# Down product of both quads of a tile as seven half-size products in place of eight, and the gate's function by ScalarE's table

## The diff under test

The down product of a tile, z (512 tokens x 512 features) times the weights (512 features x 512 outputs), is now also made of seven half-size products. For each of the two quads (a = 0, 1) a product is 6 matmuls of 256 columns, so a tile has 84 of them in place of 48 of 512 columns. The products are split in `down_begin` (the last two of the tile before and the first two of this one, 24 matmuls) after the tile's second gate_up, and `down_rest` (60 matmuls) after the next tile's first. As in gate_up, ScalarE copies partial sums between banks, three times a tile. GpSimd makes four sums of blocks of z per quad, and sums of the down weights. The gate's function is one ScalarE instruction, Gelu_apprx_tanh, per half quad, in place of Square and Tanh with three VectorE instructions between and behind them. z is split in 3 pieces of 256 and one block of 1024 elements per quad. x is updated by five instructions a tile in place of four. The buffers are rearranged and the down weights and scales are rolled by half on the host.

```diff
+            def down(bank, par, a, zblk, wblk, start=False):
+                for q in range(2):
+                    zhi, zlo = (z_blocks(a, s_, zblk, zblk + 1)[:, q * P:(q + 1) * P] for s_ in range(2))
+                    whi, wlo = (dn_blocks(par, a, s_, wblk, wblk + 1) for s_ in range(2))
+                    out_ = B[bank][:, q * HD2:(q + 1) * HD2]
+                    for k, (z, w) in enumerate(((zhi, whi), (zhi, wlo), (zlo, whi))):
+                        ins = T_.matmul(out_, z, w, start=start and q == 0 and k == 0, stop=False, skip_group_check=True)
+                return ins
+            def down_begin(t, par, last_par=None):
+                if last_par is not None:
+                    down(5, last_par, 1, ZS4, D22).then_inc(d_c12, 1)
+                    down(6, last_par, 1, Z22, DT4).then_inc(d_c21, 1)
+                pe.wait_ge(zlo_done, t * 2 + 1)
+                if last_par is not None:
+                    pe.wait_ge(x_c11, t)
+                down(4, par, 0, Z11, D11, start=True)
+                if last_par is not None:
+                    pe.wait_ge(x_w, t)
+                down(7, par, 0, ZS1, DT1, start=True)
+            def down_rest(t, par):
+                pe.wait_ge(zlo_done, t * 2 + 2)
+                down(4, par, 1, Z11, D11).then_inc(d_p1, 1)
+                down(7, par, 1, ZS1, DT1).then_inc(d_p5, 1)
+                pe.wait_ge(dq_copied, t + 1)
+                down(5, par, 0, ZS2, DT2)
+                down(5, par, 1, ZS2, DT2).then_inc(d_q, 1)
+                down(4, par, 0, Z12, D21)
+                down(4, par, 1, Z12, D21).then_inc(d_c11, 1)
+                pe.wait_ge(dv_copied, t + 1)
+                down(6, par, 0, ZS3, DT3)
+                down(6, par, 1, ZS3, DT3).then_inc(d_v, 1)
+                down(5, par, 0, ZS4, D22)
+                pe.wait_ge(dv_saved, t + 1)
+                down(6, par, 0, Z22, DT4).then_inc(d_a0, 1)
...
             def chunk(c, par):            # TensorE
...
                 with pe.Fori(1, NT) as t:
                     s = s0 + t * 2
                     gate_up(s, par, t, 0)
                     pe.wait_ge(wlo_done, c * (2 * UNITS) + 2 * UNITS)
-                    down(s - 1, par, 1, c * NT + t - 1)
+                    down_rest(t0 + t - 1, par)
                     gate_up(s + 1, par, t, 1)
-                    down(s, par, 0, c * NT + t)
+                    down_begin(t0 + t, par, par)
...
+            def z_sums():                 # GpSimd, after z_done of the quad
+                (a11, a21), (a12, a22) = z32
+                s1, s2, s3, s4 = zs
+                TT(s3, a11, a21, ALU.subtract)
+                yield TT(s1, a21, a22, ALU.add)
+                yield TT(s2, s1, a11, ALU.subtract)
+                TT(s4, a12, s2, ALU.subtract).then_inc(zs_done, 1)
...
+            def z_hi_sums(s, a):          # ScalarE, after the first bank copy of the next quad
+                act.wait_ge(zs_done, s + 1)
+                nc.scalar.copy(z_blocks(a, 0, ZS1, BLK), ab[:, :]).then_inc(zhi_done, 1)
+            def z_hi(s, a):
+                act.wait_ge(z_done, s * 2 + 2)
+                for src, dst in z_pieces(a, 0):
+                    ins = nc.scalar.copy(dst, src)
+                ins.then_inc(zA_hi, 1)
+            def down_copies(t):
+                act.wait_ge(d_p1, t + 1)
+                nc.scalar.copy(B[5], B[4]).then_inc(dq_copied, 1)
+                yield
+                act.wait_ge(d_q, t + 1)
+                nc.scalar.copy(B[6], B[5]).then_inc(dv_copied, 1)
+                yield
+                act.wait_ge(d_v, t + 1)
+                nc.scalar.copy(V_sb, B[6]).then_inc(dv_saved, 1)
...
-                        nc.scalar.activation(halves(T[b]), gate_of[b], ACT.Square,
-                                             scale=1.0 / W_SCALE).then_inc(sq_done, 1)
-                    for b in range(2):
-                        act.wait_ge(u_done, s * 2 + (b + 1))
-                        nc.scalar.activation(T[b], T[b], ACT.Tanh,
-                                             scale=GELU_A * GELU_B / W_SCALE).then_inc(th_done, 1)
+                        nc.scalar.activation(halves(T[b]), gate_of[b], ACT.Gelu_apprx_tanh,
+                                             scale=1.0 / W_SCALE).then_inc(th_done, 1)
...
+                    if a == 0 and not (first and j == 0):     # ScalarE, behind the quad's gelu
...
+                        for _ in down_copies(t - 1):
+                            pass
+                        act.wait_ge(d_a0, t)
+                    if a == 1 and not (first and j == 1):
+                        act.wait_ge(d_c21, t)
+                    z_hi(s, a)
...
                     dve.wait_ge(V_saved, s + 1)               # VectorE, one quad in its new order
                     V.tensor_tensor(B[3], B[3], V_sb, ALU.add).then_inc(V_added, 1)
                     dve.wait_ge(m3_mm, s + 1)
                     V.tensor_tensor(B[1], B[1], W_sb, ALU.add).then_inc(W_added, 1)
+                    for b in range(2):
+                        dve.wait_ge(th_done, s * 2 + (b + 1))
+                        V.scalar_tensor_tensor(halves(T[b]), halves(T[b]), MLP_SCALE / W_SCALE,
+                                               up_of[b], ALU.mult, ALU.mult).then_inc(z_done, 1)
...
+                    if a == 0 and earlier:
+                        dve.wait_ge(d_p5, t + 1)
+                        add_x(row, (0, 1), 1, B[7], x_w)
                     if i >= 0 and not last:
...
                         k += decode(i, wf, base, k)
+                    if a == 0 and earlier:
+                        dve.wait_ge(d_c11, t + 1)
+                        add_x(row, (0,), 0, B[4], x_c11)
+                        dve.wait_ge(dv_saved, t + 1)
+                        dve.wait_ge(x_w, t + 1)
+                        add_x(row, (1,), 1, V_sb, x_v)
+                    z_lo(s, a)
+                    if a == 1 and earlier:
+                        dve.wait_ge(d_c12, t + 1)
+                        add_x(row, (0,), 1, B[5], x_c12)
+                        dve.wait_ge(d_c21, t + 1)
+                        add_x(row, (1,), 0, B[6], x_c21)
+                    z_lo_sums(s, a)
```

More of the change, by code:

```diff
@@ L48 @@
 B11, B21, B22, T1, T2, T3, T4 = range(BLK)
+Z11, Z12, Z22, ZS1, ZS2, ZS3, ZS4 = range(BLK)
+D11, D22, D21, DT1, DT2, DT3, DT4 = range(BLK)
 GU_ELEMS = 2 * 2 * 2 * BLK * P
-DN_ELEMS = 2 * 2 * D
-W_HALF = GU_ELEMS + DN_ELEMS
+HD2 = D // 2
+DN_AT = 2 * GU_ELEMS
+DN_ELEMS = BLK * HD2
+W_ELEMS = DN_AT + 4096
 H_TILE = 2 * BLK * 2 * HT
@@ L131, in adaln_block_kernel @@
         gb_bc = sb("gb_bc", [P, D])
-        bv_bc = sb("bv_bc", [P, D])
         ident = sb("ident", [P, P])
@@ L257, in shaped, with dn_blocks @@
[L257 to L264, removed]
+            return a * GU_ELEMS + ((th * 2 + m) * 2 + s_) * BLK * P
+        def dn_blocks(par, a, s_, b0, b1):
+            ht2_16, st_16 = ht2_all[:, :].bitcast(F16), st[:, :].bitcast(F16)
+            if a == 0:
+                tile, at = ffw[par], DN_AT + s_ * DN_ELEMS
+            elif par == 1:
+                tile, at = hc[:, :, :, :].rearrange("p c j n -> p (c j n)").bitcast(F16), s_ * DN_ELEMS
+            elif s_ == 0:
+                tile, at = ht2_16, 0
+            elif b1 <= 4:
+                tile, at = st_16, 0
+            elif b0 == 4:
+                assert b1 == 5
+                tile, at = ht2_16, DN_ELEMS - 4 * HD2
+            else:
+                tile, at = wa, DN_AT + 2 * DN_ELEMS - 5 * HD2
+            return tile[:, at + b0 * HD2:at + b1 * HD2]
@@ new lines, in unit_part, with unit_f32, down_f32, z_blocks @@
+        def unit_part(par, i, part, s_):
+            at = gu_at(part, i // 2, i % 2, s_)
+            return ffw[par][:, at:at + BLK * P].rearrange("p (j n) -> p j n", j=BLK)
+        def unit_f32(w, part):
+            return w.rearrange("p (j a n) -> p j a n", j=8, a=2)[:, 1:, part, :]
+        def down_f32(w, b0, b1):
+            return w[:, (b0 + 1) * HD2:(b1 + 1) * HD2]
+        def z_blocks(a, s_, b0, b1):
+            at = s_ * BLK * 2 * P
+            return z16[a][:, at + b0 * 2 * P:at + b1 * 2 * P]
@@ L266, in qk_tiles_before, with z_pieces, pre_part, x_half @@
+        def z_pieces(a, s_):
+            return [(src, z_blocks(a, s_, blk, blk + 1).rearrange("p (q h u) -> p h q u", q=2, h=2))
+                    for blk, src in ((Z11, z32[0][0]), (Z12, z32[1][0]), (Z22, z32[1][1]))]
+        def pre_part(w, part):
+            return w[:, part * BLK * P:(part + 1) * BLK * P]
+        def x_half(t, r, dh):
+            return xs[:, t * GC * D:(t + 1) * GC * D].rearrange("p (r q d n) -> p r q d n", r=2, q=2, d=2)[:, r, :, dh, :]
         def qk_tiles_before(n):
@@ L396, in weight_sums, with down_sums @@
                 TT(s4, a12, s2, ALU.subtract).then_inc(ws_done, 1)
+            def down_sums(w):
+                b12, b11, b22, b21, t1, t2, t3, t4 = (w[:, j * HD2:(j + 1) * HD2] for j in range(8))
+                TT(t3, b22, b12, ALU.subtract)
```

(143 more changed lines are left out.)

163 lines of the change are left out of this document (81 added, 82 removed).

## The program it belongs to

```python
x = x + ga * attention(layernorm(x) * (1 + ca) + sa)          # unchanged by the diff
h = layernorm(x) * (1 + cb) + sb                              # 2048 tokens x 512
gate = h @ Wg.T                                               # Wg, Wu: 4096 x 512, dequantised from 4 bits
up   = h @ Wu.T
gelu = tanh(0.7978845608028654 * (gate + 0.044715 * gate**3)) * gate * 0.5 + gate * 0.5
x = x + gb * ((gelu * up) @ Wd.T)                             # Wd: 512 x 4096, dequantised from 4 bits
```

## The kernel as it stood

| what | value |
|---|---|
| time, median of 3 runs | 1222.12 us (1221.21 to 1222.95) |
| profiled execution: its time, its span | 1221.19 us, 1219.0 us |
| PE (TensorE) busy | 1183.7 us, 97% |
| DVE (VectorE) busy | 923.5 us, 76% |
| ACT (ScalarE) busy | 593.8 us, 49% |
| POOL (GpSimd) busy | 340.4 us, 28% |
| chain that ended last | PE 90%, DVE 6% |

### One profiled run, no edit

One profiled execution on the slowest core, in us unless ns is written; L12 is line 12 of the kernel. 1 busy time (PEld: TensorE's weight loads), 2 busy tenths in 40 slices (PEclk: granted clock), 3 DMA queues, 4 the chain that ended last, 5 costly groups with the idle time before them and its releaser, 6 DMA issues.

```text
span 1219.0 us, 26696 instructions
## 1 busy us (share of the span) xinstructions
PE 1183.7 (97%) x10638; PEld 863.1 (71%) x10638; DVE 923.5 (76%) x1397; ACT 593.8 (49%) x1095; POOL 340.4 (28%) x395
## 2 busy tenths in 40 slices
PE   5879999999999999999999999999999999999998
PEld 4647677776777777777777777777777777777775
DVE  8878888778788578857875887688668857885556
ACT  7515556654555445545544554454444444544433
POOL 1132354444343025204510441153024303520000
PEclk9989999999999999999999999999999999999999
DMA  9400111123011001101110010011001101100001
GB/s 349 152 1 3 37 50 47 50 64 142 19 36 35 18 19 41 45 2 36 34 37 10 29 43 24 19 35 35 20 19 35 41 12 36 34 1 1 35 34 69
DMA packets 26200, 53.31 MB, mean 44 GB/s; under 512 B 2032, under 2 KB 4080, under 8 KB 25840
## 3 DMA queue, kind: packets, MB, share of 16 engines
q1 hardware_dynamic: 26096, 51.93, 12.7%
HBM read 44.06 MB, written 7.86 MB: 43 GB/s over the span
## 4 chain that ended last, share of the span: by engine, by line
PE 90%; DVE 6%; ACT 1%; POOL 1%; issue 1%; POOLq 0%; DVEq 0%; ACTq 0%
PE banks L1276 48%; PE banks L1089 13%; PE banks L1091 12%; PE banks L1090 12%; DVE mp L938 2%; PE banks L1207 1%; PE banks L1213 1%; PE banks L1081 1%; DVE wa L799 1%; PE banks L1195 1%; DVE wa L811 0%; POOL wb L449 0%; PE banks L1076 0%; PE banks L1168 0%; DVE wb L825 0%
## 5 line engine op out<-in xcount | busy, mean ns | idle before, releaser
L1276 PE MATMUL banks<-h,wa 128*128 (+1 forms) x2688 | 299.0, 273 | 0.2 <-DVE mp L1035 0.2
L1276 PE MATMUL banks<-h,wb 128*128 (+1 forms) x2688 | 298.8, 273 | 0.3 <-issue 0.3
L1276 PEld LDWEIGHTS banks<-h,wb 128*128 128x128 f16 x2688 | 262.8, 98 | 38.3 <-issue 1.3
L1276 PEld LDWEIGHTS banks<-h,wa 128*128 128x128 f16 x2688 | 262.9, 98 | 37.7 <-issue 0.7
L1023 DVE TENSOR_TENSOR banks<-banks,mp 128x512 f32<-128x512 f32 x64 | 44.7, 698 | 163.4 <-ACT mp L674 163.4
L1043 DVE TENSOR_TENSOR mp<-mp 128x512 f16<-128x512 f32 x128 | 152.8, 1220 | 3.3
L432 POOL TENSOR_TENSOR wb<-ht,wb 128x896 f16<-128x896 f32 (+1 forms) x48 | 85.1, 1795 | 137.6 <-ACT wb L594 137.6
L683 ACT ACTIVATE mp<-banks 128x512 f32<-128x512 f32 x128 | 70.9, 597 | 100.5 <-DVE banks L1025 100.5
L1028 DVE SCALAR_TENSOR_TENSOR mp<-mp,banks 128x512 f32<-128x512 f32 x128 | 82.2, 684 | 46.4 <-ACT mp L683 46.4
L393 POOL TENSOR_TENSOR ht<-ht 128x256 f32<-128x256 f32 x28 | 20.3, 725 | 305.0 <-DVE ht L867 305.0
L674 ACT COPY mp<-banks 128x512 f32<-128x512 f32 x64 | 37.5, 585 | 130.1 <-PE banks L1276 130.1
(11 more groups left out here) (164 smaller groups left out, 1826.3 us busy)
## 6 DMA issues: line engine op xcount, KB each, us to landing
stage<-codes SPq DMA_DIRECT2D x48, 256.0 KB
stage<-scales SPq DMA_DIRECT2D x48, 256.0 KB
h<-wmod SPq DMA_DIRECT2D x6, 1024.0 KB, 13.0
xs<-x SPq DMA_DIRECT2D x8, 512.0 KB, 12.7
out<-xs SPq DMA_DIRECT2D x16, 256.0 KB, 2.2
wa<-w SPq DMA_DIRECT2D x2, 1792.0 KB, 7.7
h<-wqkv SPq DMA_DIRECT2D x3, 1024.0 KB, 14.3
w<-wb SPq DMA_DIRECT2D x4, 448.0 KB, 3.1
```

The costliest lines, as they stand in the source:

```text
L1276: ins = T_.matmul(out_, w[ws], h[hs], start=start and m == 0 and th == 0 and k == 0, stop=False, skip_group_check=True)
```

## Timing with the edit

Change in run time: +0.71%.

The kernel takes 1230.24 us (median of 4 runs, 1228.77 to 1232.32), against 1221.66 us before (4 runs). The ratio is 1.0071, with a 95% interval of 1.0053 to 1.009, so it is slower by 8.6 us. The profiled execution took 1228.77 us, with a span of 1227.0 us.

The account below looks back on a forecast made before the run. The prediction took TensorE's matmuls to bound the second layer: 34 us saved less 13 for handshakes, 16 for VectorE lateness and 4 at the end gave about 1 us; leaning faster, it forecast 1217 us, range 1195 to 1240.

Parts of the forecast that it names:

- late work on VectorE: Odd quads with decoding: late VectorE delays the next gelu and TensorE, 0.5 us a tile, 16 us; perhaps nil in most quads.
- The end: End of the kernel: a longer last down product and its z's longer way over GpSimd lose some 4 us.
- TensorE's saving: Second layer's down product: 84 narrow matmuls, about 9.3 us, replace 48 wide, about 10.4; 1.07 us a tile, 34 us saved.
- The handshakes: In down_rest, waits for the first and last copy cost about 0.2 us each, 0.4 us a tile, 13 us.
- Contention: Beside GpSimd, VectorE's low-part instructions take 1.7 us in place of 0.73; odd-quad work of about 8.5 us takes 9 to 12.
- VectorE's slack: Odd quads with decoding: VectorE's work, about 8.5 us alone, must fit the 10.2 us of down_begin and most of a gate_up.
- Gelu by table: Gate's function: ScalarE's gelu shortens a path that was hidden; no gain is counted for it.

## Looking back

### Why the prediction was wrong

The prediction was 1217 us, with a range of 1195 to 1240 us, faster as the likelier side; the time is 1230.24 us, slower by 8.6 us. Its own sum, a saving of 34 us less 13 for handshakes, 16 for late work on VectorE and 4 at the end, gave only 1 us. The other 4 us came from taking the late work as perhaps nil in most quads.

**The main cause** is the work on the sums of z that the half-size products need. With GpSimd's four sums a quad cut to a quarter of their length (three quarters left out), and the rest of the change as it is, the kernel took 1210.03 us, 20.2 us less than the change and 11.5 us less than before. They turn a loop that TensorE alone set (28.70 us a tile) into one that TensorE, ScalarE, GpSimd and VectorE set together (28.65 us on average, where 27.89 us is possible). The 1.3 us that the change is still ahead at the end of the last gate_up are outweighed by an end that is 9.3 us longer, of which the cut sums gave back only 0.4 us.

**The step that failed** is the one on late work: that it would come from VectorE in odd quads, cost 16 us, and be nil in most quads. The loss was 0.76 us a tile, 24 us, in two of three tiles, and TensorE met most of it behind ScalarE's waits for GpSimd. Some 4 us of it are in the two tiles at loop ends, where they stayed with the sums cut. The end, at 9.3 us in place of 4, is the second term that was too small.

- **TensorE's saving** was put at 1.07 us a tile, 34 us in all. It was larger: 24 matmuls of 256 columns take 2.62 us (a down product's two groups of 12 start at 718.18 and 719.49 us, and the gate_up behind them at 720.80 us), so a tile's 84 take 9.17 us. The 24 wide ones of a quad took 5.18 us (702.63 to 707.81 us before), a tile's 48 thus 10.36 us. That is 1.19 us a tile, 38 us. The prediction had taken the 9.33 us that 84 matmuls are busy, with the last one's end, for their spacing. The Trainium skill, "TensorE: Matmul & The Clock Gate", section "Wait — 56ns, not 53.3ns?", gives back-to-back matmuls as columns over 2.4 GHz plus about 2.5 ns. By that 256 columns take 109.2 ns and 512 take 215.8 ns, an estimate; the traces agree (2.62 us / 24 = 109.2 ns; 5.18 us / 24 = 215.8 ns).

- **The handshakes** of the down product, new waits for copies between banks, were put at 0.4 us a tile. The mechanism and the size were right: TensorE's weight loads wait 0.32 us for the first copy between banks and 0.30 us for the last, and a tile without other waits takes 27.89 us, 0.81 us less than before, so about 0.38 us of 1.19 us is gone.

- **VectorE late in odd quads** was put at 0.5 us a tile on average. In the changed kernel ScalarE was later still. ScalarE makes the high part of the z sums between two bank copies that TensorE waits for, and stood there 1.46 us for GpSimd; later 1.40 us for GpSimd's weight sums. That made gaps of 0.57 us and 0.29 us in the weight loads; in five tiles a wait of 2.52 us for the sums of the down weights made one of 1.39 us. The prediction had only asked when each engine would be done with z, and not what stood behind the wait in ScalarE's queue. VectorE waited only 0.41 us for that late copy. In a gate_up without waits its add starts 7.37 us behind the first matmul (1194.70 and 1202.07 us). Here that would be 728.17 us, and VectorE was free only at 728.80 us. So with ScalarE on time VectorE would have been some 0.6 us late, an estimate from these rows: the forecast lateness was there, hidden behind a larger one.

```profile
1194.70 9.33 PE L1437 MATMUL banks<-h,wb 128*128 x84
...
1202.07 0.70 DVE L1164 TENSOR_TENSOR banks<-banks,mp 128x512 f32<-128x512 f32 x1 [3.07 <-ACT mp L799]
```

- **Contention** was expected and is there, in both directions. Between 300 and 1180 us of the span VectorE's decode steps went from 415 to 688 ns and from 417 to 947 ns (512 elements) and from 694 to 1031 ns (1024 elements), while its adds with one input from the banks kept their 0.70 us. GpSimd's last sum of z took 989 ns on average and up to 1590 ns, against 0.72 us in the last tile's first quad, where there is no decode. The Trainium skill, "SBUF — State Buffer", section "Who interferes with whom", says that a VectorE instruction with two inputs in SBUF, or in a two-port mode, and a GpSimd instruction that reads SBUF exclude each other, and that one with a single SBUF input outside those modes does not contend. The adds agree with it (698 and 699 ns), and so does the low part of z, which has two inputs in SBUF (2.36 us for three pieces beside the sums, 1.22 us with the sums cut). The decode steps slowed as well; whether they run in a two-port mode is not read from a trace here.

- **VectorE's slack was small**, as the prediction said. When ScalarE's two jobs, the high parts of the z sums and of the weights, were moved behind the copies that TensorE waits for, GpSimd's low parts and then VectorE's decode came later, and the wait came back as 1.61 us at the copy between the down banks: 1247.34 us. This is the lateness that was forecast, seen in the open.

- **The end** was put at 4 us and lost 9.3 us (13.8 us before, 23.1 us after the last gate_up). In proportion this is the term that was mis-sized most. TensorE waits 4.64 us for the last z. The way that ends this wait is ScalarE's rounding of z, VectorE's low part of it, slowed by GpSimd's sums, two updates of x and VectorE's low part of the sums; GpSimd's sums, rounded by ScalarE, were ready 0.3 us before VectorE was. The products behind it, 60 matmuls and the last 12, are longer than the 24 wide ones that were left before, and start at half the clock: 12 of them took 2.74 us, against 1.47 us at full clock. With the wait filled by matmuls that nobody reads, the granted clock there went from 0.52 to 1.00 and the trace's last stretch from 30.8 to 28.8 us, but the measured time (1230.91 us) didn't show it. The output of the last four blocks of 128 rows also starts only after all five updates of x.

- **Gelu by table** was said to shorten a hidden path. That was right: put alone into the kernel before it gave 1220.4 us against 1221.54 us, no measurable difference, with 28.70 us a tile.

The profiled executions add up: 1.5 us less up to the first quad, where the runs differ anyway; 0.8 us more in the first tile; 2.4 us less in 30 tiles; 11.1 us more from the last tile's first copy on, of which 9.3 us lie behind the last gate_up and 1.8 us in a longer down_rest between the last two quads, which earlier tiles pay back in a shorter down_begin. The sum is 8.0 us, and the spans differ by 8.0 us (1219.0 and 1227.0 us).

What stays open: how much of the 20 us is GpSimd's own time and how much is that it slows VectorE's decode. Cutting the sums removes both, and no run parts them. Nor does a run show why the two tiles at loop ends are about 2 us longer than the others, which the cut sums did not remove (29.98 and 29.92 us), where before they were at most 0.8 us longer.

### What to carry to other kernels

A product of fewer matmuls is worth what the engines that prepare its operands can hide. For each engine write down its queue in one period and mark each instruction that TensorE waits for; a job that waits for a slow engine must not stand ahead of one, and moving it back only helps if the engines behind it have slack. Price the end by itself: the last operand's whole way has nothing to hide behind, and a wait there may also halve TensorE's clock for what follows, as it did behind the 4.64 us here.

### What the hardware showed that was not expected

- Moving ScalarE's two jobs by 1 to 3 us within a quad cost 17 us. Busy shares did not announce it: VectorE's was 76% before and after the change.
- The chain of waits told this before any experiment: its PE share fell from 90% to 40%, though TensorE was 95% busy. With the sums cut it was back at 88%.
- TensorE's granted clock fell to half around two waits: in the change near the first odd quad, where it had waited 2.26 us for ScalarE (0.50 from 312 to 314 us), and at the end, around 4.64 us (0.50 from 1209 to 1215 us). It stayed at 1.00 around a wait of 2.42 us at a loop end (636.34 us), so the length of the wait alone does not tell. In the kernel before, which has no such waits in the second layer, it stayed at 1.00 from 300 us until the matmuls ended.
- The first Gelu_apprx_tanh brought one table load of 1.28 us, at 298.14 us of the span. The Trainium skill, "ScalarE: Activation LUTs", section "What ACT_TABLE_LOAD costs", gives about 1283 ns for the load itself; the trace agrees.
